# Decays of a Mamba scan: three batches spread by DMA from DRAM and scanned in place, the last one by products

**Profiler page.** One profiled execution on the slowest core, in us unless ns is written; L12 is line 12 of the kernel. 1 busy time (PEld: TensorE's weight loads), 2 busy tenths in 40 slices (PEclk: granted clock), 3 DMA queues, 4 the chain that ended last, 5 costly groups with the idle time before them and its releaser, 6 DMA issues.

```text
span 299.2 us, 6186 instructions
## 1 busy us (share of the span) xinstructions
PE 270.4 (90%) x2006; PEld 226.1 (76%) x2006; DVE 247.0 (83%) x537; ACT 207.6 (69%) x406; POOL 105.1 (35%) x113
## 2 busy tenths in 40 slices
PE   3999998999979999999999999997999897967781
PEld 3878996897868878887888788986798884555681
DVE  6695658787999979786899788858999999999943
ACT  1346779869868876968977787768674579777252
POOL 7000115600180614334333237116010519554552
PEclk9999999999999999999999999999999999999996
DMA  6910000000000000000000000000000100000103
GB/s 175 412 59 3 0 3 0 2 0 0 2 2 3 0 2 0 2 0 3 1 2 0 2 0 1 3 2 0 2 0 0 41 33 2 0 2 1 70 2 141
DMA packets 3787, 7.32 MB, mean 24 GB/s; under 512 B 652, under 2 KB 1581, under 8 KB 3757
## 3 DMA queue, kind: packets, MB, share of 16 engines
q1 hardware_dynamic: 3212, 6.72, 6.0%
q10 hardware_dynamic: 544, 0.21, 0.3%
HBM read 4.83 MB, written 2.10 MB: 23 GB/s over the span
## 4 chain that ended last, share of the span: by engine, by line
PE 66%; DVE 17%; issue 8%; ACT 5%; POOL 3%; DVEq 0%; ACTq 0%; POOLq 0%
PE mamba L1075 20%; PE scores L1075 17%; PE attn_out L1075 15%; PE turn L1148 7%; PE turn L1075 3%; DVE L L990 2%; DVE neg_max L900 2%; DVE th L1027 1%; DVE sp_sum L795 1%; POOL pre L524 1%; PE mamba L1166 1%; PE mamba L1207 1%; DVE L L1002 1%; DVE scanned L1010 1%; DVE res L911 1%
## 5 line engine op out<-in xcount | busy, mean ns | idle before, releaser
L1075 PE MATMUL attn_out<-values,pT 128*128 128x129 f32 x512 | 65.8, 276 | 2.5 <-DVE res L911 2.4
L1075 PEld LDWEIGHTS attn_out<-values,pT 128*128 128x128 f32 x512 | 62.2, 191 | 7.3 <-issue 4.9
L598 ACT ACTIVATE probs<-scores,neg_max 128x512 f32<-128x512 f32 x64 | 42.9, 686 | 24.6 <-DVE neg_max L900 22.2
L900 DVE TENSOR_REDUCE neg_max<-scores 128x1 f32<-128x1024 f32 x32 | 38.9, 1216 | 10.1 <-PE scores L1075 9.5
L990 DVE TENSOR_TENSOR_SCAN L<-mamba,ident 128x512 f32<-128x512 f32 x32 | 38.7, 1216 | 5.9 <-PE mamba L1075 5.7
L604 ACT ACTIVATE pT<-turn 128x512 f32<-128x512 f32 x64 | 37.6, 596 | 6.5 <-PE turn L1148 6.4
L1148 PE MATMUL turn<-ident,probs 128*128 128x128 f32 x256 | 37.9, 274 | 0.4 <-issue 0.2
L1148 PEld LDWEIGHTS turn<-ident,probs 128*128 128x128 f32 x256 | 30.2, 142 | 5.4 <-issue 3.2
L1075 PE MATMUL scores<-h_hi,q_hi 128*128 128x512 f32 x64 | 28.8, 451 | 2.7 <-ACT probs L598 1.2
L524 POOL TENSOR_TENSOR pre<-pre,th 128x512 f32<-128x512 f32 x16 | 20.7, 1292 | 27.6 <-ACT pre L630 22.2
L1075 PE MATMUL scores<-h_hi,q_lo 128*128 128x512 f32 x64 | 25.3, 395 | 0.0
(11 more groups left out here) (204 smaller groups left out, 613.9 us busy)
## 6 DMA issues: line engine op xcount, KB each, us to landing
res<-in_x_tok SPq DMA_DIRECT2D x4, 512.0 KB, 8.2
out<-res SPq DMA_DIRECT2D x8, 256.0 KB, 2.0
x_all<-in_x SPq DMA_DIRECT2D x3, 512.0 KB, 8.6
x_all<-in_x SPq DMA_DIRECT2D x2, 256.0 KB, 3.1
winT<-in_in_wT SPq DMA_DIRECT2D x1, 194.0 KB, 7.0
wqkv<-in_qkv_w ACTq DMA_DIRECT2D x1, 192.0 KB, 4.1
wpT<-in_proj_wT SPq DMA_DIRECT2D x1, 64.0 KB, 3.6
ob_row<-in_proj_b SPq DMA_DIRECT2D x1, 64.0 KB, 6.2
```

Of the source, the lines that this page charges most:

```text
L598: act.activation(probs[:, i % 2, half_of(h)], scores[:, half_of(h)], ACT.Exp, bias=neg_max[:, i:i + 1]).then_inc(exp_done.sem, 1)
L900: V.tensor_reduce(neg_max[:, n:n + 1], scores[:, :], AX.X, ALU.max, negate=True).then_inc(max_ready.sem, 1)
L1075: return T.matmul(o, w, v, start=start, stop=stop)
```

**Starting point.**

| what | value |
| --- | --- |
| median of 3 runs | 303.53 us (302.26 to 304.07) |
| the profiled execution's own time | 301.26 us |
| its span | 299.2 us |
| granted TensorE clock, mean | 0.992 |
| TensorE matmul busy | 270.4 us (90%) |
| VectorE busy | 247.0 us (83%) |
| ScalarE busy | 207.6 us (69%) |
| GpSimd busy | 105.1 us (35%) |
| chain that ended last, TensorE's share | 66% |
| chain that ended last, VectorE's share | 17% |
| bytes moved by DMA | 7.32 MB |

**Task.**

```python
# 1. attention: group norm, q k v, softmax(q k^T / sqrt(128)) v, projection, residual
# 2. Mamba2 over 1024 tokens: layer norm, in_proj -> z, xBC, dt; causal conv of 4 taps; silu
dt = softplus(dt + dt_bias)            # (batch, token, 4 heads)
A = -exp(A_log)
def step(state, inp):                  # state: (batch, 4 heads, 32, 64)
    dt_t, x_t, B_t, C_t = inp
    dA = exp(dt_t * A)
    state = state * dA[:, :, None, None] + (dt_t[:, :, None] * x_t)[..., None] * B_t[:, None, None, :]
    y_t = einsum('bhpn,bn->bhp', state, C_t)
    return (state, y_t)
y = (ys + Dp * xs) * silu(z)
y = y * rsqrt(mean(y * y) + EPS) * rms_w
out = einsum('bld,ed->ble', y, out_w)
# 3. squeeze-and-excite gate from the pooled output, residual
```

**Modification.** For batches 0 to 2 the decays no longer pass the head mask and the products L and Dec. ScalarE writes the exponentials of the decays with a bias, `first`, of -1000 on partition 0, so that the first decay of each chunk comes out as zero, as the mask made it; TensorE transposes them as plain float32; ScalarE copies the 32 rows to SBUF (rows); a DMA writes them to a scratch in DRAM (wr). Four DMAs for each half read four rows each and spread them over 128 partitions straight into the L buffer (bc), where VectorE scans them in place. Four more read the chunk-start products into decay_in (dd), 32 partitions for each head. Batch 3 keeps the mask and the products. The stores of the output become steps of ORDER too (store), on the same SyncE queue. ORDER is a new one as a whole, for all engines.

In the diff ORDER is cut to a line of before and a few of after with the new steps; single waits whose count of zeroed buffers went from 4 to 5 are left out.

```diff
@@ -31,6 +31,7 @@
 A_LOG_MAX = 88.0
 A_SCALE = 2.0 ** -40
 DA_LOG_MIN = -200.0
+FIRST_BIAS = -1000.0
 
 
 (GNW, GNB, QB, VB, NG, NB, RMSW, DP, SE1B) = range(9)
@@ -57,76 +58,75 @@
...
-dA_rows0a res5a cd0a stats4a conv_bc3a DAT0a@0 S3b pT14a dA_T0a zt0a L0a@1 max1b PV12a xob1b th_bc0a pT15a PV13a exp2b
...
+DAT0a@2 PV5b rows0a stats1b exp12b wr0a T9b@1 pT8b inv2b res2b InBC1a@0 exp13b sp10a stats2b sp11a conv_x7a S14b bc0a
+raw_bc1a sp12a S15b pT9b th_x1a PV6b bc1a max7b h_hi0c PV7b h_hi1c sp13a h_lo0c dd0a T10b@0 term3a inv3b res3b T11b@1
+zv1a sp14a bc2a stats3b PV8b xs1a conv_bc4a ln_ve0b PV9b pT10b sp15a bc3a ln_pow0b exp14b T12b@0 inv4b sp16a pT11b
...
+stats4b Dt0b@2 q_lo0c q_hi1c inv5b c0a sp17a T13b@1 q_lo1c xob1c S0c term5a dt_x0b xdt1a sp_exp0b S1c pT12b conv_bc7a
...
@@ -260,7 +260,13 @@
         dt = sb("dt", [P, 2, R])
         la_raw = sb("la_raw", [P, 2, R])
         la = sb("la", [P, 2, R])
-        dA = sb("dA", [P, 2, 2 * R])
+
+        dA = sb("dA", [P, 2, P])
+
+        first = sb("first", [P, 1])
+
+        decay_rows = sb("decay_rows", [2 * R, 2, P])
+        rows_d = nc.dram_tensor("decay_rows_d", [BATCH - 1, 2, 2 * R, P], F32).ap()
         dA_rows = sb("dA_rows", [P, 2, P])
         dA_head = sb("dA_head", [P, 2, HEADS, P], F32R)
         chunk_decay = sb("chunk_decay", [P, 2, HEADS, HEADDIM, QUAD])
@@ -331,6 +337,10 @@
         sp_step = signal("sp_step", 2 * SP_STEPS)
         dec_ready = signal("dec_ready", 2)
         dA_ready, dA_rows_step, dA_T_ready = signal("dA_ready", 2), signal("dA_rows_step", 4), signal("dA_T_ready", 2)
+        rows_ready = signal("rows_ready", 2)
+        rows_out = [signal(f"rows_out{n}", 16) for n in range(2)]
+        spread = [signal(f"spread{c}", 16) for c in range(TILES)]
+        decay_in_ready = [signal(f"decay_in{n}", 16 * HEADS) for n in range(2)]
         cd_ready, decay_ready, l_ready = signal("cd_ready", 2), signal("decay_ready", 2), signal("l_ready", 8)
         xdt_ready, to_end_ready, xend_ready = signal("xdt_ready", 2), signal("to_end_ready", 2), signal("xend_ready", 2)
         BT_ready, M_ready = signal("BT_ready", 2), signal("M_ready", 8)
@@ -353,6 +363,10 @@
                      "Yo": [(yo_ready, 1)], "Y": [(y_ready, 1)], "Ss": [(ms_ready, 1)], "Out": [],
                      "Pl": [(pooled_ready, 1)], "SeA": [(hdn_ready, 1)], "SeB": [(tha_ready, 1)]}
 
+        def by_dma(b):
+
+            return b < BATCH - 1
+
         def fill(pe, b, kind, n):
 
             uses, memory = (TURN_USES, turn) if kind in ("V", "T") else (MAMBA_USES, mb)
@@ -361,13 +375,16 @@
                 reads = bank_read[before[0]]
                 if before[0] == "Out":
                     reads = [(o_ready, 1)] if before[2] < BATCH - 1 else [(o_raw_ready, 1)]
+                if before[0] == "DAT" and by_dma(before[2]):
+                    reads = [(rows_ready, 1)]
+                last_only = before[0] in ("DAT", "Dec") and not by_dma(before[2])
                 for read, each in reads:
-                    wait(pe, read, 0 if read is o_raw_ready else before[2], each * (before[1] + 1))
+                    wait(pe, read, 0 if read is o_raw_ready or last_only else before[2], each * (before[1] + 1))
             return memory[bank], filled[kind].sem
 
         def take(eng, b, kind, n):
 
-            wait(eng, filled[kind], b, n + 1)
+            wait(eng, filled[kind], 0 if kind in ("Dec", "L") else b, n + 1)
             return turn[TURN_USES[kind, n, b][0]] if kind in ("V", "T") else mb[MAMBA_USES[kind, n, b][0]]
 
         def half_of(n):
@@ -437,14 +454,37 @@
             sp.dma_start(se2T[:, :], se2_wT).then_inc(out_w_in.sem, 16)
             for b in range(1, BATCH):
                 sp.dma_start(res[:, b, :, :], x_tok[b]).then_inc(res_in[b].sem, 16)
-            for b in range(BATCH):
-                for n in range(2):
+
+            def step(kind, n, b):
+                if kind == "wr":
+                    wait(sp, rows_ready, b, n + 1)
+                    sp.dma_start(rows_d[b, n], decay_rows[:, n, :]).then_inc(rows_out[n].sem, 16)
+                elif kind == "bc":
+
+                    wait(sp, rows_out[n // QUAD], b, 16)
+                    wait(sp, filled["Y"], b - 1, n // QUAD + 1)
+                    c = n % QUAD
+                    sp.dma_start(L[:, HEADS * n:HEADS * (n + 1), :].rearrange("p h i -> p (h i)"),
+                                 rows_d[b, n // QUAD, HEADS * c:HEADS * (c + 1), :].rearrange("(a h) i -> a (h i)", a=1)
+                                 .broadcast_to([P, HALF])).then_inc(spread[n].sem, 16)
+                elif kind == "dd":
+
+                    wait(sp, rows_out[n], b, 16)
+                    wait(sp, yo_ready, b - 1, n + 1)
+                    for h in range(HEADS):
+                        sp.dma_start(decay_in[h * HEADDIM:(h + 1) * HEADDIM, half_of(n)].rearrange("d (c i) -> d c i", c=QUAD),
+                                     rows_d[b, n, R:2 * R, :].rearrange("(a c h) i -> h a c i", a=1, h=HEADS)[h]
+                                     .broadcast_to([HEADDIM, QUAD, P])).then_inc(decay_in_ready[n].sem, 16)
+                elif kind == "store":
                     four = slice(QUAD * n, QUAD * (n + 1))
                     if b == BATCH - 1:
                         wait(sp, fin_last, 0, n + 1)
                     else:
                         wait(sp, fin_ready, b, n + 1)
                     sp.dma_start(out[b][:, four, :], res[:, b, four, :]).then_inc(out_sent[n].sem, 16)
+
+            for kind, n, b, _ in STEPS:
+                step(kind, n, b)
             for n in range(2):
                 sp.wait_ge(out_sent[n].sem, 16 * BATCH)
 
@@ -479,6 +519,7 @@
                 pool.memset(sp_coef[:, :, k:k + 1], 1.0 / (2 * (TERMS - k) - 1)).then_inc(consts_done.sem, 1)
 
             pool.memset(dA_rows[:, :, :], 0.0).then_inc(zeros_done.sem, 1)
+            pool.memset(dA[:, :, :], 0.0).then_inc(zeros_done.sem, 1)
             pool.memset(hdn[:, :], 1.0).then_inc(zeros_done.sem, 1)
             pool.memset(BT[:, :, 0:STATE], 0.0).then_inc(zeros_done.sem, 1)
             pool.memset(C0[:, :], 0.0).then_inc(zeros_done.sem, 1)
...
@@ -674,11 +715,13 @@
                     act.activation(dte[:, n, :], dta[:, n, :], ACT.Exp, scale=-1.0).then_inc(dte_ready.sem, 1)
                 elif kind == "dA":
                     wait(act, sp_step, b, SP_STEPS * (n + 1))
-                    wait(act, dA_rows_step, b - 1, 2 * n + 2)
-                    act.activation(dA[:, n, 0:R], la[:, n, :], ACT.Exp, scale=1.0 / A_SCALE).then_inc(dA_ready.sem, 1)
+                    act.wait_ge(zeros_done.sem, 5)
+                    wait(act, filled["DAT"], b - 1, n + 1)
+                    act.activation(dA[:, n, 0:R], la[:, n, :], ACT.Exp, bias=first[:, :], scale=1.0 / A_SCALE
+                                   ).then_inc(dA_ready.sem, 1)
                 elif kind == "dec":
 
-                    wait(act, dA_rows_step, b - 1, 2 * n + 2)
+                    wait(act, filled["DAT"], b - 1, n + 1)
                     bank = take(act, b, "Cum", n)
                     act.activation(dA[:, n, R:2 * R], bank[:, 0:R], ACT.Exp, scale=1.0 / A_SCALE).then_inc(dec_ready.sem, 1)
                 elif kind == "cd":
@@ -690,6 +733,10 @@
                                    bank[:, R:2 * R].rearrange("s (c h) -> s h c", h=HEADS)[:, :, chunks]
                                    .unsqueeze(2).broadcast_to([P, HEADS, HEADDIM, QUAD - 1]),
                                    ACT.Exp, scale=1.0 / A_SCALE).then_inc(cd_ready.sem, 1)
+                elif kind == "rows":
+                    wait(act, rows_out[n], b - 1, 16)
+                    bank = take(act, b, "DAT", n)
+                    act.activation(decay_rows[:, n, :], bank[0:2 * R, 0:P], ACT.Copy).then_inc(rows_ready.sem, 1)
                 elif kind == "decay":
                     wait(act, yo_ready, b - 1, n + 1)
                     bank = take(act, b, "Dec", n)
...
@@ -771,12 +818,13 @@
             step_done(V.tensor_tensor(head_mask[:, :, 1:P], row_head[:, 0, :].unsqueeze(2).broadcast_to([P, HEADS, P - 1]),
                                       row_chunk[:, 1, :].unsqueeze(2).broadcast_to([P, HEADS, P - 1]), ALU.add))
             dve.wait_ge(consts_done.sem, 9 + TERMS)
+            step_done(V.tensor_scalar(first[:, :], ident[:, 0:1], FIRST_BIAS, None, ALU.mult))
 
             def rows_split(rows, value, signal, b, n):
 
                 k = value.shape[1]
                 V.tensor_copy(rows[:, 0:k].bitcast(F32R), value).then_inc(signal.sem, 1)
-                wait(dve, signal, b, 2 * n + 1)
+                wait(dve, signal, 0, 2 * n + 1)
                 V.tensor_tensor(rows[:, k:2 * k], value, rows[:, 0:k], ALU.subtract).then_inc(signal.sem, 1)
 
             def softplus(b, n, k):
@@ -945,6 +993,8 @@
                         wait(dve, dte_ready, b, n + 1)
                     else:
                         wait(dve, sp_step, b, SP_STEPS * n + k)
```

(68 more changed lines are left out.)

111 lines of the change are left out of this document (38 added, 73 removed).

**Estimate beforehand.** The prediction took TensorE to bound the kernel where the change acts: 14.7 us of its products removed, 55% or 8 us coming back, 303.5 - 8 = 295.5 us, with 287 to 304 us as the range.

**After the run.** Change in run time: -2.5%.

The kernel after took 294.92 us, median of 4 runs (294.83 to 296.21), beside 303.1 us before. The ratio is 0.9746, with a 95% interval of 0.9717 to 0.9775: faster by 2.5%, about 7.7 us. In this and all later ratios a run more than 1.5% above the fastest of its kernel is left out as a slow one, though the median printed beside the ratio counts it.

The account below looks back on a forecast made before the run.

Parts of the forecast that it names:

- What bounds the kernel is TensorE: Where the change acts, 110 to 160 us, TensorE is busy 49.1 of 50 us, VectorE 43.5, ScalarE 39.6.
- 14.7 us of TensorE removed: Batches 0 to 2: 24 products spreading L (11.9 us) and 6 spreading the incoming decay (2.8 us) leave TensorE.
- 55% of it comes back: Of the 14.7 us off TensorE 8 us shows, as VectorE and waits between engines bind more often.
- VectorE loses 4.1 us and the small splits: VectorE drops six head-masked copies at 683 ns, 4.1 us, and the small splits, which got no size.
- The scans take the same time: VectorE's scans stay at 1,216 ns each, assumed unchanged with both operands now in SBUF.
- Two DMA legs, 4 to 6 us, can be hidden: Write to DRAM and spreads delay each half some 4 to 6 us, hidden behind the attention of other batches.
- the six feared: Rival: late spreads make VectorE's scans wait 2 to 3 us in each of six halves, 310 us; slower by over 1%: 0.12.
- The order: The new order of steps has room to hide the DMA delay behind other batches' attention; no gain of its own sized.
- The tail gets nothing: After the attention, from 260 to 280 us, VectorE leads with 19.1 of 20 us; no gain there.

Follow-up runs that it names:

- the short products: Kernel before in its own order, the 24 L and 6 Dec products of batches 0 to 2 cut from 512 to 16 columns: 302.25 us, ratio 0.9957.

**Why the prediction was right in the time and wrong in where it comes from.**

The main cause of the measured gain: the change takes some 7 us of work off VectorE and about as much real time off TensorE, and a new order of all steps packs what is left. Given back to the kernel after, six copies of the decays under the head mask, with the two small instructions ahead of each that split a value in two (7.3 us of VectorE's work), cost 5.3 us of the 7.7 us gained (301.25 us, ratio 0.9922). Thirty products on TensorE cost 2.6 us (298.38 us, 0.9831), and both together cost 9.6 us, more than the gain (305.35 us, 1.0063). So VectorE's relief is the larger part.

**The time.** Forecast 295.5 us, measured 294.92. Faster, as forecast. That the two lie so close is luck: the next points show a term of TensorE that was too large and a term of VectorE that was left out, and they cancelled.

**"What bounds the kernel is TensorE."** This step failed in part. TensorE was busy 49.1 of 50 us in the middle of the kernel before, but VectorE with 43.5 us counted for more than that share tells. With VectorE's old load put into the kernel after, VectorE stayed busy for 47.7 of the 50 us from 160 to 210 us and TensorE fell from 47.9 to 44.4. A relief of TensorE alone, by cutting the same products from 512 to 16 columns in the kernel before, gained 1.3 us.

**"14.7 us of TensorE removed."** Mis-sized by two. The durations of the removed products sum to 14.4 us by the rows before and after, but TensorE's busy total fell by 6.2 us, and 30 products of the same form added 7.0 us. (The kernel after with only VectorE's load put back has the same products at a mean clock of 0.989, close to the 0.992 of the kernel before, and there TensorE's total is 262.9 us, 7.5 us less than before.) Pipelined products overlap in their rows, and their mean durations can't be summed. The Trainium skill ("Perfetto Trace Analysis", section "Identifying the Most-Contended Engine") says that TensorE's matmul busy share is a poor measure of how near the engine is to its limit, because pipelined instructions look smaller in the trace. The trace here agrees that rows of pipelined products mislead, but the other way round: summed, they look larger, 14.4 us of rows for 6.2 us of busy time.

**"55% of it comes back."** A factor of judgement on the wrong size. Of 7.0 us given back to TensorE 2.6 showed, and of 7.3 us given back to VectorE 5.3.

**"VectorE loses 4.1 us and the small splits."** The splits (a copy and a subtraction at each of six places) are not small: they sum to 3.3 us, one of the copies with 1,252 ns and the others with 155 to 182. With the masked copies that is 7.4 us. VectorE's total fell by 7.1 us, though the scans took 2.1 us more, so the totals don't match term by term. This relief was named but left out of the sum, and was its main term.

**"The scans take the same time."** Wrong by 2.1 us: 24 scans in place took 1,302 ns in the mean against 1,216, with a median of 1,212 and a longest of 2,244. Three scans make up the difference (1,523, 2,085 and 2,244 ns), and all three run beside GpSimd instructions of 128x512. From the timeline of the kernel after:

```profile
92.12 3.38 DVE L1043 TENSOR_TENSOR_SCAN L<-L,ident 128x512 f32<-128x512 f32 x2
92.12 2.29 POOL L545 TENSOR_TENSOR h_lo<-h,h_hi 128x512 fp32r<-128x512 f32 x1
```

Two scans took 3.38 us where two take 2.33 elsewhere. The first of the two took its usual 1,212 ns, and there the GpSimd instruction beside it was the one to be stretched, to 2.29 us from 1.3 to 1.5 in its five other calls. Before, with one input in PSUM, the longest of 32 scans was 1,225 ns, though 12 of them ran beside GpSimd. With no transfer in the program at all the mean in place was again 1,302 ns. The Trainium skill ("SBUF — State Buffer", section "Who interferes with whom") says that a VectorE instruction with two inputs in SBUF contends with a GpSimd instruction that reads SBUF, while DMA doesn't contend with the engines; both halves agree with these rows, though most of the 24 scans met no large GpSimd instruction and kept their time.

**"Two DMA legs, 4 to 6 us, can be hidden."** Right: 1.4 + 3.9 us, no wait before any scan, and a kernel without the transfers, less the 2.3 us that its own zeroing cost at the start, was no faster (ratio 0.976 against 0.975). Stalls came only when the same route ran in the old order (the order of the kernel before, with the new steps put in by hand), in two places and not in the six feared: 311.3 us, with 8.1 us of waits for spreads.

**The order.** The prediction took it as a means to hide latency. It is more: in the old order the same relief is worth nothing even without a transfer (about 305.9 us, after the delay of its zeroing), and cutting the work of both engines in the kernel before itself gave 304.28 us, ratio 0.999. Yet with both loads back the new order was no faster than the old. So neither half of the change gained alone, in the one placement of each that was run; whether another order could turn the relief into time, or a better one carry the old loads, was not tried.

**What the relief turned into in the old order** is seen in the waits; that they are the cause is argued. ScalarE waited 22.2 us for VectorE's maxima in the kernel before, 22.1 us with the short products and 23.9 us in the old order without transfers, so no relief shortened it. The maxima waited longer for TensorE's scores: 9.5 us, then 12.5 and 20.0. In the new order ScalarE's wait was 9.8 us, and 11.0 us with both loads back: it is the order that shortens this wait, and only together with the relief does that give time.

**The granted clock** does not explain it. In the profiled execution of the old order without transfers it stood at 0.93 from 85 to 110 us and at 0.86 from 210 to 235 us, and the profiled executions of the kernels before and after kept 1.00 there. But over all runs the mean clock is 0.972 against 0.979 for the kernel before, some 2 us at most (an estimate, 0.007 of 306 us). That can be why this run lies 2 us above the kernel before, and not why it lacks the gain of 7.7. And with the short products it is 0.982 against 0.980. In the window where it first fell with the short products, from 85 to 90 us, TensorE was busy 3.02 of 5 us; the kernel before was busy 3.04 of 5 us there and kept its clock. The Trainium skill ("TensorE: Matmul & The Clock Gate", section "HAM oscillation — how this bites in real kernels") says that gaps in TensorE's work let the clock drop. The rows agree with it only in that TensorE had idle time before the fall; the kernel before had as much in the same stretch, without one.

**"The tail gets nothing."** Nearly right: in the profiled executions it is 51.4 us behind the attention and was 52.8, although the clock from 260 to 280 us was 0.83 (1.00 before). VectorE leads there and not TensorE, with 18.8 of 20 us busy.

**What to carry to other kernels.**

Don't sum the mean durations of pipelined products as time that their removal frees: compare the engine's busy total, or add the same products back and see. When two engines are both over 80% busy, price the relief of each, since the second may be the larger term, and price small instructions by their count. A relief of work may show only once the order is remade for it; here, in the old order, it became waits between engines. And before a granted clock is compared between two traces, look at how much it differs between runs of one kernel.

**What the runs showed of the hardware that was not expected.**

- A product of 16 columns costs far more than 16/512 of one of 512: its row lasted 256 ns in the median, that of 512 columns 476 ns. Cutting 30 of 40 products took the two groups from 19.6 to 13.6 us, 0.20 us for each cut product.
- The mean granted clock differs between executions of one kernel: 0.970 to 0.992 for the kernel before, 0.969 to 0.992 with 30 of its products cut to 16 columns. Falls of the clock inside the attention, worth 3.4 us in a profiled execution of the second and none in one of the first, are within that spread.
- 24 spreads of 256 KB from four rows in DRAM landed in 3.9 us each (median), and had no visible effect on the engines.
- A VectorE instruction with both inputs in SBUF can be stretched beside GpSimd: three of 24 scans, from 1.2 to as much as 2.2 us, and one of six masked copies, from 0.68 to 1.76 us. Elsewhere the GpSimd instruction was the one stretched, from 1.3 to 2.3 us.
